# Softmax denominators and masked-key weights as 32x32 numbers passed through DRAM, and an attention loop written out

### What does this kernel compute?

```python
scores = jnp.einsum('bknh,bqnh->bnqk', keys, queries) / jnp.sqrt(jnp.asarray(H, scores_dtype(residual)))
q_idx = jnp.arange(S)[:, None]
k_idx = jnp.arange(S)[None, :]
causal_mask = q_idx < k_idx
scores = jnp.where(causal_mask[None, None, :, :], jnp.asarray(EPS, scores.dtype), scores)
probs = jax.nn.softmax(scores, axis=3)
weighted = jnp.einsum('bnqk,bknh->bqnh', probs, values)
```

### What does the change do?

The masked weight is computed once for each query on 8 partitions from the row of maxima (two ScalarE operations of 8 x 128), written to DRAM, and read back in two shapes: spread over 64 partitions for each head, as the 128 x 512 operand of the numerator, and as numbers in 32 partitions (32 x 2 x 16 for each group), which GpSimd multiplies by the count of later keys once in a pair. ScalarE copies the 128 x 512 denominators out of PSUM. One row of each head is moved to 32 partitions (32 x 32 numbers), VectorE adds and inverts there, and the result goes through DRAM and comes back spread over 128 x 512 for the last multiplication. The "bc" entries and their matmuls are gone. The numerator has two buffers; group 1 and 0 of a pair are multiplied in the next pair's slots. The attention's loops over pairs are written out on all engines, with constants in the waits, and the work of the seventeenth pair is left out.

```diff
-FIN = [("vt", 0, 3), ("bc", 3, 30), ("vt", 3, 50), ("den", 3, 60), ("bc", 2, 68), ("mt", 3, 72), ("vt", 2, 86),
-       ("mt", 2, 96), ("den", 2, 98), ("bc", 1, 101), ("den", 1, 110), ("vt", 1, 112), ("mt", 1, 114),
-       ("bc", 0, 118), ("mt", 0, 119), ("den", 0, SLOTS)]
+FIN = [("vt", 0, 3), ("vt", 3, 50), ("den", 3, 60), ("mt", 3, 72), ("vt", 2, 86), ("mt", 2, 96), ("den", 2, 98),
+       ("den", 1, 110), ("vt", 1, 112), ("mt", 1, 114), ("mt", 0, 119), ("den", 0, SLOTS)]
 NFIN = len(FIN)
+MASKED_SLOT = {3: 30, 2: 68, 1: 101, 0: 118}
+MASKED_DEN_TILE = 6
+INVERT_SLOT = {3: 67, 2: 105, 1: 117, 0: SLOTS + 7}
+NORMAL_SLOT = {3: 75, 2: 113, 1: SLOTS + 5, 0: SLOTS + 15}
...
-        keys_after = sb("keys_after", [P, CH])
+        keys_after = sb("keys_after", [32, 4, 2, 16])
...
-        m_row = sb("m_row", [8, 4, P], F32R)
+        rows = sb("rows", [40, 4, P], F32R)
+        m_row, e8 = rows[0:8], rows[32:40].bitcast(F32)
...
+                def keep_masked(j, c):
+                    sp.wait_ge(e_ready, START + nth(j, c) + 1)
+                    sp.dma_start(kept[j % 2, c], e8[:, c, :]).then_inc(e_kept, 16)
+                def load_masked(i):
+                    sp.wait_ge(e_kept, START + 64 * (i + 1))
+                    sp.wait_ge(masked_den_ready, START + i)
+                    sp.dma_start(e_sq[:, :, :, :].rearrange("p g h e -> p (g h) e"),
+                                 kept[i % 2].rearrange("g (h r) t -> (g h) (r t)", h=2).rearrange(
+                                     "a (p e) -> p a e", e=16)).then_inc(e_sq_in, 16)
+                def spread_masked(i, c):
+                    if nth(i, c) >= 2:
+                        sp.wait_ge(masked_num_ready, START + nth(i, c) - 1)
+                    for h in range(2):
+                        sp.dma_start(e0[64 * h:64 * h + 64, c % 2, :],
+                                     kept[i % 2, c, 4 * h:4 * h + 4].rearrange("r (o t) -> o (r t)", o=1).to_broadcast(
+                                         [64, CH])).then_inc(e0_in[c % 2], 16)
+                def take_den(i, c):
+                    sp.wait_ge(fin_read, START + fin_before(i, fin_index("den", c)) + 1)
+                    sp.wait_ge(inverse_ready, START + nth(i, c))
+                    for h in range(2):
+                        sp.dma_start(den_sq[:, h, :], den_rows[64 * h:64 * h + 1, :].rearrange("o (p e) -> o p e", e=16)
+                                     ).then_inc(den_sq_in, 16)
+                def put_inverse(i, c):
+                    sp.wait_ge(inverse_ready, START + nth(i, c) + 1)
+                    sp.dma_start(inverses[c % 2].rearrange("h (p e) -> p h e", e=16), inverse[:, :, :]
+                                 ).then_inc(inverse_kept, 16)
+                def spread_inverse(i, c):
+                    sp.wait_ge(inverse_kept, START + 16 * (nth(i, c) + 1))
+                    if nth(i, c) >= 2:
+                        sp.wait_ge(o_ready, START + nth(i, c) - 1)
+                    for h in range(2):
+                        sp.dma_start(scale[64 * h:64 * h + 64, c % 2, :],
+                                     inverses[c % 2, h:h + 1].to_broadcast([64, CH])).then_inc(scale_in[c % 2], 16)
...
-                with sp.Fori(0, N) as i:
-                    for c in PROJ_CHUNKS[2:4]:
-                        load_x(i + 1, c)
-                    load_weights(i + 2)
-                    for c in PROJ_CHUNKS[0:2]:
-                        load_x(i + 2, c)
-                    for c in GROUPS:
-                        sp.wait_ge(pv_done, START + NT * i + LAST_TILE[c] + 1)
-                        install(i + 1, c)
-                        install_max(c, fin_before(i, fin_index("mt", c)) + 1)
-                        sp.wait_ge(o_ready, START + 4 * i + (3 - c) + 1)
-                        sp.dma_start(ot[i // n_pairs, i % n_pairs, 3 - c], o_out[:, c % 2]).then_inc(o_stored[c % 2], 16)
+                        keep_masked(0, c)
+                for i in range(N):
+                    more = i + 1 < N
+                    if i:
+                        spread_inverse(i - 1, 1)
+                        install_chunk(i, 0)
+                        take_den(i - 1, 0)
+                        store_heads(i - 1, 1)
+                        put_inverse(i - 1, 0)
+                    if more:
+                        load_x(i + 1, 1)
+                    load_masked(i)
+                    spread_masked(i, 3)
+                    if i:
+                        spread_inverse(i - 1, 0)
+                    spread_masked(i, 2)
+                    if i:
+                        store_heads(i - 1, 0)
+                    if more:
+                        load_x(i + 1, 0)
+                    if i + 2 < N:
+                        load_weights(i + 2)
+                        load_x(i + 2, 3)
+                        load_x(i + 2, 2)
+                    spread_masked(i, 1)
...
+                    take_den(i, 3)
+                    put_inverse(i, 3)
+                    spread_inverse(i, 3)
+                    if more:
+                        install_max(3, fin_before(i, fin_index("mt", 3)) + 1)
+                        keep_masked(i + 1, 3)
+                    store_heads(i, 3)
...
+                        if t == MASKED_DEN_TILE:
+                            pool.wait_ge(after_ready, START + 1)
+                            pool.wait_ge(e_sq_in, START + 16 * (i + 1))
+                            if i >= 2:
+                                pool.wait_ge(total_ready, START + 4 * (i - 1))
+                            g.tensor_tensor(masked_den[:, i % 2], e_sq[:, :, :, :], keys_after[:, :, :, :],
+                                            ALU.mult).then_inc(masked_den_ready, 1)
...
+                        masked_weight(j, c, written)
+                    else:
+                        act.wait_ge(den_sq_in, START + 32 * nth(j, c))
+                        nc.scalar.copy(den_rows[:, :], ps_fin[:, :]).then_inc(fin_read, 1)
+                def masked_weight(j, c, written):
+                    act.wait_ge(fin_read, START + written)
+                    act.wait_ge(e_kept, START + 64 * j)
+                    nc.scalar.activation(e8[:, c, :], m_row[:, c, :].bitcast(F32), ACT.Relu,
+                                         scale=-SCORE_SCALE).then_inc(above_ready, 1)
+                    act.wait_ge(above_ready, START + nth(j, c) + 1)
+                    nc.scalar.activation(e8[:, c, :], e8[:, c, :], ACT.Exp, bias=masked_bias[32:40, 0:1],
+                                         scale=-1.0).then_inc(e_ready, 1)
...
-                def masked_part(i, group, read):
-                    dve.wait_ge(fin_read, START + read)
-                    base = 3 * (4 * i + 3 - group)
+                def masked_part(i, group):
+                    n = nth(i, group)
+                    dve.wait_ge(e0_in[group % 2], START + 32 * (2 * i + (3 - group) // 2 + 1))
                     dve.wait_ge(tail_ready, START + 4 * (i + 1))
-                    e.tensor_scalar(e0[:, :], e0[:, :], 1.0, None, ALU.min).then_inc(step, 1)
-                    dve.wait_ge(step, START + base + 1)
+                    dve.wait_ge(num_ready, START + n)
                     e.scalar_tensor_tensor(masked_num[:, :], v_sum[:, cols(group)], v_tail[:, group:group + 1],
-                                           e0[:, :], ALU.subtract, ALU.mult).then_inc(step, 1)
-                    e.scalar_tensor_tensor(masked_den[:, :], keys_after[:, :], float(CH * (3 - group)),
-                                           e0[:, :], ALU.add, ALU.mult).then_inc(step, 1)
+                                           e0[:, group % 2, :], ALU.subtract, ALU.mult).then_inc(masked_num_ready, 1)
                 def take_numerator(i, group):
+                    n = nth(i, group)
                     dve.wait_ge(pv_done, START + NT * i + LAST_TILE[group] + 1)
-                    dve.wait_ge(step, START + 3 * (4 * i + 3 - group) + 2)
-                    dve.wait_ge(o_ready, START + 4 * i + 3 - group)
-                    e.tensor_tensor(num[:, :], ps_o[:, :], masked_num[:, :], ALU.subtract).then_inc(num_ready, 1)
-                def denominator(i, group, written):
-                    n = 4 * i + 3 - group
-                    dve.wait_ge(fin_written, START + written)
-                    dve.wait_ge(step, START + 3 * n + 3)
-                    e.tensor_tensor(den[:, :], ps_fin[:, :], masked_den[:, :], ALU.add).then_inc(fin_read, 1)
-                def invert(i, group, quarter, written):
-                    if quarter == 0:
-                        dve.wait_ge(fin_read, START + written)
-                    part = den[:, P * quarter:P * (quarter + 1)]
-                    e.reciprocal(part, part).then_inc(counted, 1)
+                    dve.wait_ge(masked_num_ready, START + n + 1)
+                    if n >= 2:
+                        dve.wait_ge(o_ready, START + n - 1)
```

(148 more changed lines are left out.)

32 lines of the change are left out of this document (6 added, 26 removed).

### Where does the old version spend its time?

The page is one execution under the profiler, slowest core; times in us unless marked ns, Lnnn a source line. Parts: engine busy times, 40 slices in busy tenths (PEclk is TensorE's granted clock), DMA queues, the critical chain, the costliest instruction groups (busy, mean ns, idle before and its releaser), DMA issues. The chain is left out here.

```text
span 2925.1 us, 38808 instructions
## 1 busy us (share of the span) xinstructions
PE 2514.2 (86%) x10364; PEld 1247.1 (43%) x10364; DVE 1892.0 (65%) x4369; ACT 792.6 (27%) x1060; POOL 1268.0 (43%) x1124
## 2 busy tenths in 40 slices
PE   4589898989999898989898989898989893787787
PEld 3234444444434343434343444444444442665664
DVE  3666776768686867676767676776767683435435
ACT  1113232323333232323232323333323330101101
POOL 0016464646464555546463736464646360011010
PEclk8669999999999999999999999999999996988998
DMA  4331323222223232323223231313222225120120
GB/s 130 110 88 53 91 60 75 67 69 67 70 65 87 61 84 63 85 51 84 70 66 76 59 87 49 94 50 86 67 69 67 69 67 169 72 86 14 72 86 14
DMA packets 176692, 215.46 MB, mean 74 GB/s; under 512 B 76817, under 2 KB 94417, under 8 KB 176593
## 3 DMA queue, kind: packets, MB, share of 16 engines
q1 hardware_dynamic: 176592, 214.57, 28.0%
HBM read 80.48 MB, written 26.74 MB: 37 GB/s over the span
## 5 line engine op out<-in xcount | busy, mean ns | idle before, releaser
L534 POOL TENSOR_TENSOR acc<-acc,probs 128x512 f32<-128x512 f32 (+1 forms) x960 | 1084.4, 1162 | 566.8 <-ACT probs L754 564.8
L624 PE MATMUL ps_s<-qq,kk 128*128 128x512 f32 (+3 forms) x1284 | 654.6, 510 | 56.5 <-ACT probs L754 38.2
L754 ACT ACTIVATE probs<-ps_s 128x1024 f32<-128x1024 f32 (+2 forms) x640 | 552.6, 897 | 420.5 <-PE ps_s L626 272.0
L802 DVE TENSOR_REDUCE partial<-ps_bg 128x1 f32<-128x512 f32 x816 | 548.0, 685 | 136.7 <-PE ps_bg L565 129.8
L565 PE MATMUL ps_bg<-k_bf,q_pad 128*128 128x512 bf16 (+3 forms) x1360 | 521.2, 384 | 130.0 <-DVE partial L802 80.4
L645 PE MATMUL ps_o<-probs,v 128*64 128x512 f32 (+3 forms) x2560 | 608.4, 567 | 0.0
L626 PE MATMUL ps_s<-qm,kl 128*128 128x512 f32 (+3 forms) x1284 | 481.6, 375 | 0.0
L552 PE MATMUL ps_bg<-xs,w_in 128*128 128x512 f32 x816 | 390.1, 603 | 22.5 <-DMA xs<-xn_turned 17.8
L565 PEld LDWEIGHTS ps_bg<-k_bf,q_pad 128*128 128x128 bf16 x1360 | 136.2, 100 | 615.9 <-DVE partial L802 324.8
L527 POOL TENSOR_TENSOR acc<-probs 128x512 f32<-128x512 f32 x96 | 120.7, 1278 | 544.0 <-ACT probs L754 544.0
L624 PEld LDWEIGHTS ps_s<-qq,kk 128*128 128x128 f32 x1284 | 258.1, 201 | 224.4 <-ACT probs L754 112.9
(11 more groups left out here) (108 smaller groups left out, 2112.7 us busy)
## 6 DMA issues: line engine op xcount, KB each, us to landing
xs<-xn_turned SPq DMA_DIRECT2D x70, 512.0 KB, 3.7
kk<-hi_k SPq DMA_DIRECT2D x272, 128.0 KB, 2.4
c_o_in<-heads_turned SPq DMA_DIRECT2D x10, 2048.0 KB, 7.9
qq<-hi_q SPq DMA_DIRECT2D x136, 128.0 KB, 2.4
qq<-lo_q SPq DMA_DIRECT2D x136, 128.0 KB, 2.4
qm<-hi_q SPq DMA_DIRECT2D x136, 128.0 KB, 2.4
kl<-lo_k SPq DMA_DIRECT2D x136, 128.0 KB, 2.4
heads_turned<-o_out SPq DMA_DIRECT2D x64, 256.0 KB, 2.0
```

The costliest lines, as they stand in the source:

```text
L534: g.tensor_tensor(acc[h][:, group % 2, q0:q0 + w], acc[h][:, group % 2, q0:q0 + w], probs[h][:, t % NP_SLOTS, at:at + w], ALU.add).then_in ...
L624: pe.matmul(out, kk[h][:, kb * P:(kb + 1) * P], qq[h][:, q], start=True, stop=False, skip_group_check=True)
L754: nc.scalar.activation(probs[h][:, t % NP_SLOTS, 0:width], ps_s[:, h, 0:width], ACT.Exp, scale=SCORE_SCALE).then_inc(p_ready, 1)
L802: e.reduce_max(to, ps_bg[:, n % 2, 0:w], AX.X).then_inc(max_read, 1)
```

### How long did it take before?

| what | value |
|---|---|
| median of three runs | 2928.91 us |
| the profiled execution's own time | 2926.89 us |
| span of its profile | 2925.1 us |
| TensorE (PE) busy | 2514.2 us, 86% |
| VectorE (DVE) busy | 1892.0 us, 65% |
| GpSimd (POOL) busy | 1268.0 us, 43% |
| ScalarE (ACT) busy | 792.6 us, 27% |
| multiplications of the normalised output: first and last start | 274.7 and 2440.5 us |

### What did the forecast say?

The prediction took TensorE, with its waits for VectorE, to bound the attention. Its terms summed as 2929 - 50 - 75 - 55 + 6 = 2755 us, 8 times in 10 between 2700 and 2825 us.

### What happened to the run time?

The kernel now needs 5.8% less time.

The kernel after takes 2760.06 us (median of 4 runs, 2758.53 to 2764.45), the kernel before, run beside it, 2932.57 us. The ratio is 0.9415, 95% interval 0.9394 to 0.9437: 172 us less. The two profiles, 2925.1 and 2762.7 us, differ by 162.4 us.

The account below looks back on a forecast made before the run.

Parts of the forecast that it names:

- TensorE sets the pace.: Inside the attention TensorE bounds the kernel: 128.3 us of work in a pass of 140 us, the rest mostly waits for VectorE.
- The matmuls that spread the maxima, 50 us "straight off the path".: Attention, first 15 pairs: the removed spreading matmuls save their full 50 us of TensorE time (53.1 us for 16 pairs).
- Two thirds of the waits for VectorE vanish, 75 us.: In 15 passes, less VectorE work between maxima removes two thirds of TensorE's waits for free maxima buffers, saving 75 us.
- The last pass, 55 us less: The last pass loses its seventeenth of the background work; with GpSimd's 75 us nearly its limit, 55 us are saved.
- 6 us lost to the round trips at the end: At the very end, group 0's three DMA hops replace four reciprocals of 0.93 us, costing 6 us.
- The parts named for the 55: Last pass: 31 us of bfloat16 scores, 23 us of projections and 8 us of waits removed; 55 counted of about 65.
- The strongest way to be slower, the in-order queue delivering queries and keys late.: SyncE's queue delays the next pair's stacks, 15 us standstill in each of 15 passes, about 2975 us; slower given 0.05.

### Why the sum came out and two of its terms did not

**The main cause is VectorE's work between the maxima.** The kernel went from 2932.57 to 2760.06 us, 172 us less, of which the profiles show 119 in the first 15 passes. With sixteen reciprocals, four minima and four products put back in each pass on spare tiles, and nothing else, the kernel after rose from 2760 to 2899 us and a pass from 132.0 to 140.6 us (140.0 before the change). Two PSUM buffers of scores couple TensorE to VectorE. Whatever VectorE does between two maxima delays the next buffer, and TensorE's idle stretch then lowers its granted clock as well (0.66 over the 10 us behind a wait of 3.8 us). Of the 8.6 us that a pass grew, 5.3 were idle time and 3.2 were the same matmuls taking longer. The second cause is the work for a seventeenth pair, now left out of the last pass: left out of the kernel before, together with the loop written out, it took 51 us off.

That the forecast of 2755 us came within 5 us of the measured time is in part luck: two terms of the sum were wrong in opposite directions, and a third was missing.

- **"TensorE sets the pace."** This held only in part. TensorE was busy 128 of 140 us, but the pass was set by TensorE together with its waits for VectorE. As a rule for pricing TensorE's work it failed, as the next point shows.
- **The matmuls that spread the maxima, 50 us "straight off the path".** Mis-sized. Put back alone they cost 19 us in 15 passes and 25 us in all. The 50 us were the busy time of their line, and that overlaps with the lines beside it: with these matmuls back TensorE was busy only 23.8 us longer in the 15 passes. Another 5 us stood where TensorE had been idle anyway.
- **Two thirds of the waits for VectorE vanish, 75 us.** The waits themselves behaved so: 111.5 us before and 31.2 us after in about 15 passes (190 to 2300 us and 190 to 2140 us), 80 us less. But as the price of VectorE's work 75 us was too low. Putting it back cost 129 us in the passes, since it also held the scores (24 us of waits with VectorE's maxima) and brought the clock back from 0.97 to 0.95. It overstates the price somewhat: a spare minimum took 0.73 us on average, 0.42 before.
- **The last pass, 55 us less, and 6 us lost to the round trips at the end.** Net 49 us forecast, 41 us measured (34.1 in the last pass and 7.2 before the last store). The parts named for the 55 add up to 62 us, and not to about 65. The 6 us were right, though the terms named for them give 3.5 (three hops of 2.4 us less four reciprocals of 0.93): from the end of the last denominator matmul to the end of the last product it was 5.0 us before and 10.7 us after. With the new scheme the last pass is longer than with the loop change alone (108.5 against 101.5 us), and a step was missing in the forecast: VectorE's addition of 32x32 numbers stood for 25.2 us until GpSimd's sums ended, and TensorE waited 17.3 us for what came behind it. With a gap made for it the last pass took 96.2 us. The 7.2 us were not foreseen either: the last store had stood on SyncE's queue behind copies for the unused pair.
- **The strongest way to be slower, the in-order queue delivering queries and keys late.** It is real but a third of the size feared: 5.4 us of waiting in a pass (0.9 before) against 15. The sum had put it at nothing. In the same windows as above this wait rose from 17.4 to 80.7 us, which takes back 63 of the 80 us that the waits for VectorE had lost. Issuing these copies first gave 6 us in all, less than the runs can tell apart, because other transfers then came late and VectorE, then TensorE, waited for them.

For the passes 125 us were forecast and 119 came. The parts don't add up when each is taken alone (19 + 129 us against 119 in the passes; 51 + 25 + 139 us against 172 over the whole), because they share waits; the late copies, a wait that the change added, stand against them. By the records a pass lost 6.7 us of TensorE's busy time and 1.2 us of its idle time. An estimate that counts the some 2 us of matmuls missing from the records after as busy makes that 4.7 and 3.2 us; 1.6 of the 4.7 are the matmuls that went. With VectorE's work back, a pass is as long without the spreading matmuls (140.6 us) as it was with them and the old loop (140.0 us), though the wait for the copies is also some 3 us longer there. What the late copies cost the kernel after stays open, since moving them only moved the wait.

### What carries over to other kernels?

Where a busy engine is fed through two buffers by a less busy one, price the second engine's operations by how they bunch between two hand-overs, not by its busy share. 6.5 us a pass in blocks cost more here, by difference, than 15.1 us spread out (90 against 49 us), though GpSimd's sums had stretched some of the blocks. And the busy time of one line of matmuls can be far more than what its removal brings, as lines overlap: 50 us by their line cost 19 us in the passes when put back. A row-shaped quantity (one number a query) is worth computing on few elements: 230.9 us of reciprocals became 21.8 us, at the price of round trips that want slots of slack on the one queue that issues them. When background work ends in a last pass, look at what it had been spacing out.

### What did the runs show of the hardware that was not expected?

A VectorE operation with two inputs in SBUF can be kept out by GpSimd for a whole row of its operations. In the kernel after, the addition of 32x32 numbers took 25.24 us instead of 0.18 us. GpSimd had then been working without a gap for 39 us, began 23 more operations while the addition stood, and the addition ended with the row. The same addition took 25.26 us in three other kernels: with only the reciprocals put back, with all of VectorE's work put back, and with the spreading matmuls put back. With the one gap made for it, the next group's addition took 4.91 us. In the kernel that issues the keys' copies ahead of the inverse it was a 128x512 product, with both inputs in SBUF, that stood for 15.47 us. Each time the end fell on the end of GpSimd's row, within 0.6 us. The Trainium skill, "SBUF — State Buffer", section "Who interferes with whom", says that a VectorE instruction with two SBUF inputs contends with a GpSimd instruction that reads SBUF, and that the port pair they share is an exclusive lock. The trace agrees that VectorE is kept out; for how long goes beyond one instruction of GpSimd (1.27 us each here). It is not always so long: the product masked_num, also with two SBUF inputs, took 1.61 us inside such a row in the kernel in which GpSimd pauses once, against 0.64 us alone. What decides between a short stand and a long one was not tried. Short ones stood in the kernel before too: in one group of each pass masked_num took 1.64 us instead of 0.75 and masked_den 1.75 instead of 0.68, in the block behind which TensorE waited 3.8 us.
